# A memory layer's table product: every second weight tile split into rounded pieces, where it was three of four

## The edit

`split(jp)` is `jp % GROUP < SPLIT`. Tiles 0, 2, 4, ... are now split, where it was all but 3, 7, 11, ...; the odd ones take the fp32 branch. The table's pieces for the next head are made in two instructions of each kind in a turn, four tiles of eight each, read with a stride of two tiles, where it was four of each kind, of three adjacent tiles.

```diff
-GROUP, SPLIT = 4, 3
+GROUP, SPLIT = 2, 1
+SPLIT_TILES = 8
...
-    QUADS = JT // 4
+    EIGHTHS = JT // SPLIT_TILES
     PER_TURN = splits(JT)
-    PARTS = QUADS // B
-
-    PART_AT = ((11, 13), (19, 25), (26, 27), (29, 30))
+    PARTS = EIGHTHS // B
+
+    PART_AT = ((11, 19), (26, 30))
...
         def table_split_before(hd, jp):
 
-            return (hd - 1) * QUADS + jp // 4
+            return (hd - 1) * EIGHTHS + jp // SPLIT_TILES
 
         def table_parts(hd, q):
 
-            at = slice(splits(4 * q), splits(4 * q + 4))
-            raw = table[:, hd % 2, 4 * q:4 * q + at.stop - at.start, :]
+            tiles = slice(SPLIT_TILES * q, SPLIT_TILES * (q + 1))
+            at = slice(splits(tiles.start), splits(tiles.stop))
+            raw = table[:, hd % 2, tiles].rearrange("p (u s) d -> p u s d", s=GROUP)[:, :, 0, :]
             return raw, thigh[:, hd % 2, at, :], tlow[:, hd % 2, at, :]
...
-                e.wait_ge(s["thigh"], (hd - 1) * QUADS + q + 1)
+                e.wait_ge(s["thigh"], (hd - 1) * EIGHTHS + q + 1)
```

## The computation

```python
q = (x @ Wq).reshape(b, n, HEADS, DIM) * DIM ** (-0.5)
kv_scores, indices = _pk(x, Wq_pk, pk_keys)          # 16 best of 64 x 64 pairs, softmax
k = jnp.einsum('bnhk,bnhkd->bnhd', kv_scores, keys_table[ind])
v = jnp.einsum('bnhk,bnhkd->bnhd', kv_scores, values_table[ind])
sim = jnp.einsum('bihd,bjhd->bhij', q, k)
attn = jax.nn.softmax(jnp.where(causal, sim, neg), axis=-1)
out = jnp.einsum('bhij,bjhd->bhid', attn, v)
return out.transpose(0, 2, 1, 3).reshape(b, n, HEADS * DIM) @ Wo
```

## Baseline

| | |
|---|---|
| time, median of 3 runs | 809.49 us (808.27 to 810.32) |
| the profiled execution, its own time | 810.12 us |
| its span on the slowest core (core 6) | 808.3 us |
| mean granted TensorE clock, core 6 | 0.983 |
| PE (TensorE matmul) busy | 768.1 us, 95% of the span |
| DVE, ACT, POOL busy | 698.8, 657.8, 601.5 us |
| L1063, fp32 product | 256 records, 133.3 us |
| L1060 + L1065 + L1068, split product | 3 x 384 records, 215.5 + 153.9 + 154.7 us |
| L982, POOL low part of the weight | 384, 1316 ns each, 496.1 us |
| L1259, ACT high part of the weight | 384, 637 ns each, 244.4 us |
| L1361 and L1367, DVE table pieces of 384 elements | 56 of each, 636 and 1250 ns each |

### Its profile

How to read it: one execution, slowest core, us unless ns; L and a number is a source line. 1 busy time by engine, 2 the same in 40 slices (tenths; PEclk the granted TensorE clock), 3 DMA queues, 4 the chain that set the end, 5 groups by cost and what they waited for, 6 DMA issues and landing times. The chain is left out here.

```text
span 808.3 us, 14488 instructions; the slowest of 8 cores (802.5 to 808.3 us)
## 1 busy us (share of the span) xinstructions
PE 768.1 (95%) x4200; PEld 537.6 (67%) x4200; DVE 698.8 (86%) x2018; ACT 657.8 (81%) x1348; POOL 601.5 (74%) x697
## 2 busy tenths in 40 slices
PE   7978699999999999999999999999999999998886
PEld 6937456766676767676767676667676767676565
DVE  6787589999999999999999999999999997755546
ACT  7532689998999999999999998999999999974641
POOL 1540699887888888988888989788889898872510
PEclk9999699999999999999999999999999999999989
DMA  8200000030002000200020002000200000000000
GB/s 227 95 1 1 1 1 0 1 105 1 2 1 105 1 2 1 105 2 1 2 105 1 1 1 105 1 1 2 104 2 1 2 1 2 1 1 1 2 1 14
DMA packets 4520, 20.23 MB, mean 25 GB/s; under 512 B 2207, under 2 KB 2790, under 8 KB 3386
## 3 DMA queue, kind: packets, MB, share of 16 engines
q1 hardware_dynamic: 4442, 19.30, 7.1%
HBM read 19.04 MB, written 0.26 MB: 24 GB/s over the span
## 5 line engine op out<-in xcount | busy, mean ns | idle before, releaser
L982 POOL TENSOR_TENSOR k_wlow<-k_w,k_whigh 128x512 fp32r<-128x512 f32 x384 | 496.1, 1316 | 76.3 <-ACT k_whigh L1259 76.2
L1448 DVE SCALAR_TENSOR_TENSOR k_w<-bank,k_ew 128x512 f32<-128x512 f32 x512 | 346.0, 681 | 28.2 <-PE bank L1068 11.6
L1255 ACT ACTIVATE k_ew<-bank 128x512 f32<-128x512 f32 x512 | 302.8, 603 | 13.2 <-PE bank L1037 12.2
L1259 ACT ACTIVATE k_whigh<-k_w 128x512 fp32r<-128x512 f32 x384 | 244.4, 637 | 35.4 <-DVE k_w L1448 33.9
L1060 PE MATMUL bank<-k_whigh,k_thigh 128*128 128x512 f32 x384 | 215.5, 561 | 2.9 <-ACT k_kvs L1271 2.9
L1037 PE MATMUL bank<-k_pieces,k_sel 128*128 128x512 f16 x512 | 198.2, 388 | 4.8 <-DVE k_w L1448 3.5
L1068 PE MATMUL bank<-k_wlow,k_thigh 128*128 128x512 f32 x384 | 154.7, 403 | 0.8 <-POOL k_wlow L982 0.8
L1065 PE MATMUL bank<-k_whigh,k_tlow 128*128 128x512 f32 x384 | 153.9, 401 | 0.0
L1063 PE MATMUL bank<-k_w,k_table 128*128 128x512 f32 x256 | 133.3, 602 | 0.0
L1037 PEld LDWEIGHTS bank<-k_pieces,k_sel 128*128 128x128 f16 x512 | 53.8, 106 | 86.8 <-issue 49.5
L1060 PEld LDWEIGHTS bank<-k_whigh,k_thigh 128*128 128x128 f32 x384 | 74.6, 194 | 25.5 <-issue 16.9
(11 more groups left out here) (303 smaller groups left out, 1125.5 us busy)
## 6 DMA issues: line engine op xcount, KB each, us to landing
k_table<-in_table SPq DMA_DIRECT2D x8, 2048.0 KB, 8.8
k_sel<-in_pair_sel SPq DMA_DIRECT2D x1, 512.0 KB
wtab<-in_w_tables SPq DMA_DIRECT2D x1, 288.0 KB, 3.0
bxcx<-in_ssm_bc SPq DMA_DIRECT2D x1, 256.0 KB, 3.2
wk<-in_wq_pk_keys SPq DMA_DIRECT2D x1, 256.0 KB, 6.0
out<-h SPq DMA_DIRECT2D x2, 128.0 KB, 2.0
e_w<-in_w SPq DMA_DIRECT2D x1, 130.0 KB
wq<-in_wq SPq DMA_DIRECT2D x1, 128.0 KB
```

Of the source, the lines that this page charges most:

```text
L982: G.tensor_tensor(wlow[:, r, :], wt[:, r, :], whigh[:, r, :].bitcast(F32), ALU.subtract).then_inc(s["wlow"], 1)
L1255: A.activation(ew[:, g % 4, :], Z[g % 4][:], ACT.Exp).then_inc(s["exp"], 1)
L1259: A.activation(whigh[:, g % RING, :], wt[:, g % RING, :], ACT.Copy).then_inc(s["whigh"], 1)
L1448: V.scalar_tensor_tensor(wt[:, g % RING, :], Z[g % 4][:], -SHIFT, ew[:, g % 4, :], ALU.is_ge, ALU.mult).then_inc(s["weight"], 1)
```

## A guess before measuring

The prediction took TensorE to bound the kernel where the change acts: 809.5 us, plus 20.5 us for 128 dearer fp32 tiles, less 3 us of waits, gives 827 us, with 820 to 832 us holding it 8 times in 10.

## On the chip

The kernel now needs 1.1% more time.

The kernel after takes 820.1 us (median of 4 runs, 819.9 to 821.5), against 809.9 us before (4 runs): a ratio on record of 1.0108, with a 95% interval of 1.006 to 1.0157. By the two medians it is about 10 us slower, by the ratio 8.7 us, where 17.5 us were forecast.

A forecast was written before the change was run, and what follows sets the result against it.

The forecast's parts named there:

- TensorE bounds the memory stage: Memory stage: TensorE is busy 99.93 us of 100, while POOL, ACT and DVE have 5 to 12 us to spare.
- An fp32 tile is 0.16 us dearer than a split one: On TensorE, 128 tiles turned from split to fp32 add 20.5 us, all on the path.
- About 3 us come back: Relief of ACT, POOL and DVE gives back only TensorE's recorded waits for them, counted as 3 us.
- The sum: Whole kernel: 809.5 us plus 20.5 us for fp32 tiles, less 3 us of waits, gives 827 us.
- The other side: Waits for POOL and ACT could hide in TensorE's modelled busy time: about 798 us; chance of faster by over 0.3%: 0.05.
- The even pitch of the split tiles: On TensorE's timeline, neighbouring split tiles took 0.91 to 0.93 us, taken as a sign against hidden waits.

## Afterwards

### Why the forecast had the direction right and the size wrong

What was measured is 809.9 us before and 820.1 us after, where 827 us was forecast. The kernel is slower because 128 tiles are now multiplied in fp32, at about 0.15 us more each. It is less slow than forecast because the kernel before held waits of TensorE that the change removed, most of them hidden in its busy time.

The table has the fourteen full turns between the second and the sixteenth, in us: on a core on which no table for the next head came late, and on the slowest core of the profile.

| kernel | time | turns, no late table | turns, slowest core |
|---|---|---|---|
| before | 809.9 (810.5 in 14 later runs) | 557.11 | 559.98 |
| after | 820.1 | 569.72 | 570.11 |
| before, first low table piece at tile 19 in place of 13 | 805.1 | 552.99 | 553.83 |
| after, first low table piece at tile 13 in place of 19 | 824.3 | 571.61 | 573.13 |
| before, the same 128 tiles in fp32, all other work kept | 825.9 | 569.63 | 573.52 |
| before, without ACT's and POOL's work for the same tiles from the second turn on | 811.1 | 557.21 | 558.78 |

**TensorE bounds the memory stage, so that relief of the others counts only by what TensorE waits for: right, but busy was read as not waiting.** It is busy 99.93 us of 100 before and 100.00 us after, at full granted clock; yet in each turn before with table pieces 0.2 to 0.5 us of that was a wait. With ACT's roundings and POOL's subtractions left out for the same tiles from the second turn on, the kernel took 811.1 us against 810.5 us.

**An fp32 tile is 0.16 us dearer than a split one: right to 0.01 us, and this is the cause of the slowdown.** Between two pair-score matmuls lie 1.08 us for an fp32 tile and 0.91 us for a split one, in both traces. Without the pair scores, a product takes 0.86 us in fp32 and about 0.70 us in three matmuls of rounded operands. Compared where neither kernel has the first low table piece at tile 13, the fourteen full turns take 553.0 us with three tiles of four split and 569.7 us with every second: 16.7 us for 112 tiles, 0.149 us each. For 128 tiles that is 19.1 us, 1.4 us less than the 20.5 us in the forecast. With the fp32 product alone, all other work kept, the kernel took 825.9 us. The Trainium skill, FP8 and Floating Point Precision, section TensorE Precision Notes, says that true fp32 takes four passes through the array. The trace agrees: 0.86 us is four times 0.215 us, where a single fp16 matmul of that size, the pair scores, takes 0.22 us.

**About 3 us come back: this term was mis-sized, and it is the step that failed.** On the slowest cores about 7.8 us came back: 4.1 and 2.5 us in the fourteen turns, and about 1.2 us in the first. The term was read from the waits recorded on PE (3.5 us for DVE's weights, 2.9 us behind ACT's copy, 0.8 us for POOL), and of the waits for DVE it was said that they fall mostly in the first turn. The record gave back 2.4 us: POOL's 0.8 us, and 1.6 us for DVE in two turns with a late table. The 1.9 us for DVE in the first turn and ACT's 2.9 us stayed as they were. But the kernel before held two losses that this view does not show as PE's idle time, or not as what they cost:

- 4.1 us in fourteen turns on every core. DVE made the first low piece of the next head's table at tile 13 of each turn, 1.40 us on average, and so came late to the attention sum that frees a bank at tile 16. The transpose behind it was held up, and each turn in which pieces are made was 0.2 to 0.5 us longer. The view of waits had it under the transpose's weight load (6.2 us of idle time, 13 times). With that one piece moved to tile 19 and all else as before, the kernel took 805.1 us against 810.5 us, and the turns on an undisturbed core 552.99 us against 557.11 us.
- 2.9 us more on the core that ended last. Twice, the next table landed 0.25 and 0.83 us late, and each of the two turns took 1.5 us longer than on a core without; PE's record has 0.8 us of each. In the kernel after, DVE waited longer for tables on its slowest core (2.5 us in five waits, where it was 1.1 us in two), but the turns were only 0.4 us longer than on a core without these waits. On its core 7 a table came 1.2 us late and the turns took 569.7 us, as on an undisturbed core.

The first loss went whole and the second but for 0.4 us, by two ways. With the fp32 tiles alone the undisturbed turns already took 569.6 us, as in the kernel after, but those of the slowest core 573.5 us. And the change moved the low piece from tile 13 to tile 19: with the piece put back at tile 13 the changed kernel took 824.3 us against 820.1 us, its undisturbed turns 1.9 us longer and those of its slowest core 3.0 us. Starting from the kernel before, either of the two alone removed the first loss; with late tables the place of the piece decided. The pieces of the changed kernel are also fewer and larger (512 elements), and what that alone does was not tried.

**The sum.** On the slowest core of either profile the spans differ by 9.9 us. The fourteen turns account for 10.1 us: 16.7 us of price, less 4.1 us and 2.5 us of waits. The last turn adds 1.1 us, the part behind it 0.2 us. The stretch up to the second turn takes 1.5 us less, and all of that lies ahead of the first score matmul of the memory stage (69.55 us against 71.03 us), where the cores of one profile differ by 4 us among themselves; it is put down to scatter. From that matmul to the mark of the second turn both take 61.2 us, although eight tiles there are dearer by 1.2 us in all. So about 1.2 us came back there too. 0.8 us of waits for POOL's low parts are gone from it; no run relieved ACT and POOL in the first turn by itself, so the cause of this part stays open. Over the eight cores of the two profiles the mean span grew by 11.9 us: the forecast was nearer for a typical core than for the slowest.

**The other side.** The way to a faster kernel, that waits for ACT and POOL hide in the modelled busy time, was half right: waits did hide there, but they were DVE's, and 0.3 us a turn, where faster tiles would have needed 0.23 us in each tile. The even pitch of the split tiles, which spoke against it, was read at the start of a turn, and the wait sits in one tile in its middle.

### What to carry to other kernels

Price a change on a saturated TensorE by the start-to-start distance of the same matmuls, in every position of the loop and on several cores. One clean pair gives the price of the new work; only the positions that are longer than their twins show what the old kernel still loses, and here a slower TensorE took those losses back. When a helper's instruction moves together with the main change, ask what stands behind it in its own queue. And where the slowest of eight cores sets the time, look at what a late transfer costs: here 2.9 us of the 810 us before, and 0.4 us after.

### What the runs showed of the hardware

The same DVE subtraction of 128x384 table elements took between 566 and 1660 ns (kernel before; columns: count, minimum/median/maximum in ns, first and last start):

```profile
L1367 DVE TENSOR_TENSOR k_tlow<-k_table,k_thigh x56: 566/1158/1660, 105.7 to 647.2; 128x384 fp32r<-128x384 f32 x56
```

At tile 13 it took 1.40 us on average on core 1 of the kernel before; at tile 19, on core 3 of the kernel with only the piece moved, 0.70 us. So moving it not only cleared the queue ahead of the attention sum but halved the instruction. Its length follows the POOL subtraction beside it (kernel before, core 6):

```profile
463.27 1.28 POOL L982 TENSOR_TENSOR k_wlow<-k_w,k_whigh 128x512 fp32r<-128x512 f32 x1
463.59 1.37 DVE L1367 TENSOR_TENSOR k_tlow<-k_table,k_thigh 128x384 fp32r<-128x384 f32 x1
```

POOL ends at 464.55 and DVE at 464.96, 0.41 us later. All 56 pieces of this core started while a POOL subtraction was running, and 55 of them ended 0.41 to 0.43 us after it, whatever their length. The kernel after, core 3, has pieces of 512 elements with a POOL subtraction running and without:

```profile
475.15 1.28 POOL L984 TENSOR_TENSOR k_wlow<-k_w,k_whigh 128x512 fp32r<-128x512 f32 x1 [0.64 <-ACT k_whigh L1261]
475.50 1.48 DVE L1369 TENSOR_TENSOR k_tlow<-k_table,k_thigh 128x512 fp32r<-128x512 f32 x1
...
491.11 0.68 DVE L1369 TENSOR_TENSOR k_tlow<-k_table,k_thigh 128x512 fp32r<-128x512 f32 x1
```

The 14 that met one ended 0.55 us after it and took 0.85 to 1.57 us; the 14 that met none took 0.68 us each. The Trainium skill, SBUF — State Buffer, section Who interferes with whom, says that a DVE instruction with two SBUF inputs contends with a GpSimd instruction that reads SBUF, that the contention is an exclusive lock, and that the order of issue decides who blocks. The traces agree, by the 0.41 and 0.55 us above. With a third of POOL's subtractions left out, the piece at tile 13 still took 1.41 us, as the subtraction that it met was not one of those.
